# Token halves, earlier gathers and a split last product in a gated attention and expert block

### Which function is being tuned?

```python
x1 = x + tanh(g_xattn) * attention(layernorm(x), ctx)      # relu features, normalised, then @ Wo + bo
h  = layernorm(x1)
shared = ln(silu(h @ sw1.T + sb1) * (h @ sw2.T + sb2)) @ sw3.T + sb3
x_moe = h[index_b, index_t]                                # 512 rows
shared_scores = sigmoid(x_moe @ sg_w.T + sg_b)
expert_scores = sigmoid(x_moe @ eg_w.T + eg_b)
e = argmax(expert_scores + exp_bias)
weights = softmax([shared_scores, expert_scores[e]])
z = ln(silu(x_moe @ ew1[e].T + eb1[e]) * (x_moe @ ew2[e].T + eb2[e]))
row = shared[index] * weights[0] + (z @ ew3[e].T + eb3[e]) * weights[1]
out = x1 + tanh(g_ffn) * shared.at[index_b, index_t].set(row)
```

### Which lines change?

The split of the attention rows goes by token halves instead of by channel chunks, and the projection waits for one half at a time. The low part of the first shared z moves from GpSimd to VectorE, the second gather goes ahead of the second scale, VectorE takes the statistics of the gathered rows ahead of the first shared output, and their last tile has a semaphore of its own. The transposes of the gathered rows go by tile. Two groups of fillers shrink from 10 to 4 and from 10 to 2. On GpSimd the third masked low part comes ahead of the last scale. The fourth transpose of z goes inside the third down product, and the last down product goes by output halves, the second into another bank.

```diff
             def out_proj(b, dsts):
-                pe.wait_ge(aT_ready, 2 * b + 2)
                 for n, dst in enumerate(dsts):
+                    pe.wait_ge(aT_ready, 2 * b + 1 + n)
...
-            keep_busy(10)
+            keep_busy(4)
             out_proj(NB - 1, (bank[2], bank[3]))
...
             z_t(2)
-            keep_busy(10)
-            pe.wait_ge(xgn_ready, 1)
-            for k in range(KD):
-                transposes(xgn, bank[k], k, pe_xgt)
+            keep_busy(2)
+            for t in range(MT):
+                pe.wait_ge(xgn_ready, t + 1)
+                for k in range(KD):
+                    last = pe.transpose(bank[k][:, t * P:(t + 1) * P], xgn[:, t, k * P:(k + 1) * P], ident_sb[:])
+                    if t == MT - 1:
+                        last.then_inc(pe_xgt, 1)
             keep_busy(6)
...
             def expert_down(t):
                 pe.wait_ge(zTm_ready, t + 1)
-                pe.wait_ge(zTml_ready, t + 1)
+                if t < MT - 1:
+                    pe.wait_ge(zTml_ready, t + 1)
...
+                if t == MT - 1:
+                    expert_down_last(t)
+                    return
                 for j in range(EP):
                     last = mm3(down_bank[t % 2][:], cut(zTm2, ALL, t % 2, j), cut(ew2, ALL, KD * EP + j), j == 0, j == EP - 1)
+                    if t == MT - 2 and j == 0:
+                        z_expert_t(MT - 1)
                 last.then_inc(pe_ym, 1)
+            def expert_down_last(t):
+                for r in range(2):
+                    dst = halves((down_bank[t % 2], bank[0])[r])[:, r, :]
+                    cols_ = slice(r * D, r * D + D)
+                    if r == 0:
+                        for j in range(EP):
+                            hi = zTm2[0][:, t % 2, j]
+                            pe.matmul(dst, hi, ew2[0][:, KD * EP + j, cols_], start=(j == 0), stop=False)
+                            pe.matmul(dst, hi, ew2[1][:, KD * EP + j, cols_], start=False, stop=False)
+                        pe.wait_ge(zTml_ready, t + 1)
+                        for j in range(EP):
+                            last = pe.matmul(dst, zTm2[1][:, t % 2, j], ew2[0][:, KD * EP + j, cols_], start=False,
+                                             stop=(j == EP - 1))
+                    else:
+                        pe.wait_ge(h_step, 2 * EP * MT)
+                        for j in range(EP):
+                            last = mm3(dst, cut(zTm2, ALL, t % 2, j), cut(ew2, ALL, KD * EP + j, cols_), j == 0, j == EP - 1)
+                    last.then_inc(pe_ym, 1)
...
-            z_expert_t(3)
             expert_down(2)
             expert_down(3)
...
-            def output_hi(b, c):
-                act.wait_ge(at_ready, T * b + T)
-                act.activation(aT2[0][:, c, :], at[:, c, :], ACT.Copy).then_inc(aT_hi, 1)
+            def output_hi(b, n):
+                act.wait_ge(at_ready, T * b + 2 * n + 2)
+                half = slice(2 * n * P, 2 * n * P + 2 * P)
+                act.activation(aT2[0][:, :, half], at[:, :, half], ACT.Copy).then_inc(aT_hi, 1)
...
             def gathered_norm():
                 for t in range(MT):
-                    last = act.activation(xgn[:, t, :], xg[:, t, :], ACT.Identity, bias=nrg[:, t:t + 1], scale=rsg[:, t:t + 1])
-                last.then_inc(xgn_ready, 1)
+                    act.activation(xgn[:, t, :], xg[:, t, :], ACT.Identity, bias=nrg[:, t:t + 1], scale=rsg[:, t:t + 1])\
+                       .then_inc(xgn_ready, 1)
...
             def output_lo(b):
-                for c in range(KD):
-                    dve.wait_ge(aT_hi, 2 * b + c + 1)
-                    low(aT2[1][:, c, :], at[:, c, :], aT2[0][:, c, :], aT_ready)
+                for n in range(2):
+                    dve.wait_ge(aT_hi, 2 * b + n + 1)
+                    half = slice(2 * n * P, 2 * n * P + 2 * P)
+                    low(aT2[1][:, :, half], at[:, :, half], aT2[0][:, :, half], aT_ready)
...
             swiglu(1)
             swiglu_stats(1)
+            dve.wait_ge(z_hi, 1)
+            low(zT2[0][1], z_full[0], zT2[0][0], zT_ready)
             swiglu(2)
             swiglu_stats(2)
             rows_lo(NB + 3)
-            shared_out(0, 2)
-            dve.wait_ge(xg_in, 16 * MT)
+            dve.wait_ge(xg_in, 16 * (MT - 1))
             for t in range(MT):
+                if t == MT - 1:
+                    dve.wait_ge(xg_last, 16)
                 last = dve.bn_stats(stg[:, t, :], xg[:, t, :])
...
+            shared_out(0, 2)
             swiglu(3)
...
             gather_x1(0)
-            z_low(0)
+            gather_x1(1)
             rs3_pow(1)
-            for t in range(1, MT):
-                gather_x1(t)
+            gather_x1(2)
+            gather_x1(3)
             rs3_pow(2)
...
             z_expert_low(2)
+            masked_low(2)
             expert_scale(3)
-            masked_low(2)
             z_expert_low(3)
             masked_low(3)
```

More of the change, by code:

```diff
@@ L262, in flamingo_block @@
         ebw_ready = sem("ebw_ready")
+        xg_last = sem("xg_last")
         y_step, xg_full = sem("y_step"), sem("xg_full")
@@ L1367, in combine @@
                 dve.wait_ge(y_step, t + 1)
-                dve.scalar_tensor_tensor(fin[:, t, :], halves(b)[:, 1, :], cwp[:, t, 1:2], base[:, t, :],
+                if t == MT - 1:
+                    dve.wait_ge(pe_ym, MT + 1)
+                dve.scalar_tensor_tensor(fin[:, t, :], halves(bank[0] if t == MT - 1 else b)[:, 1, :], cwp[:, t, 1:2], base[:, t, :],
                                          ALU.mult, ALU.add).then_inc(fin_ready, 1)
@@ L1526, in gather_x1 @@
                 pool.indirect_dma_start(xg[:, t, :], None, scratch_x1, bass.IndirectOffsetOnAxis(ap=gidx[:, t:t + 1], axis=0))\
-                    .then_inc(xg_in, 16)
+                    .then_inc(xg_last if t == MT - 1 else xg_in, 16)
             def norm_x1(n):
```

### What did one profiled run look like?

How to read it: one execution, slowest core, us unless ns; L and a number is a source line. 1 busy time by engine, 2 the same in 40 slices (tenths; PEclk the granted TensorE clock), 3 DMA queues, 4 the chain that set the end, 5 groups by cost and what they waited for, 6 DMA issues and landing times.

```text
span 197.5 us, 5228 instructions
## 1 busy us (share of the span) xinstructions
PE 178.9 (91%) x2052; PEld 137.3 (70%) x2052; DVE 133.2 (67%) x354; ACT 104.3 (53%) x207; POOL 117.6 (60%) x152
## 2 busy tenths in 40 slices
PE   7879899989999999999997889989799999999870
PEld 5677565869577885778865678979577568676550
DVE  5777688398653956538565589597684667988860
ACT  4437696183762657626574456774864755222200
POOL 1021888998899658990049197777320227666771
PEclk9999999999999999999999999999969999999998
DMA  6999520073008500090110003023200303011011
GB/s 166 291 361 361 189 106 3 0 251 126 3 2 276 201 0 0 0 265 0 66 42 3 3 0 106 27 74 115 84 24 0 109 0 108 0 53 56 0 63 45
DMA packets 12113, 17.68 MB, mean 90 GB/s; under 512 B 1192, under 2 KB 9512, under 8 KB 12096
## 3 DMA queue, kind: packets, MB, share of 16 engines
q1 hardware_dynamic: 11200, 15.77, 24.4%
q0 software_dynamic: 608, 1.58, 2.6%
q10 hardware_dynamic: 288, 0.12, 0.2%
HBM read 11.17 MB, written 4.72 MB: 80 GB/s over the span
## 4 chain that ended last, share of the span: by engine, by line
PE 55%; DVE 20%; ACT 6%; POOL 6%; DMA 5%; issue 5%; SPq 1%; DVEq 0%; POOLq 0%; ACTq 0%
PE bank L368 11%; PE bank L370 10%; PE bank L369 9%; DVE at L1328 4%; PE bank L425 4%; PE bank L445 4%; PE bank L450 3%; DMA xs<-in_x 3%; PE bank L434 3%; PE bank L382 2%; PE bank L417 2%; DVE ctx_lo L1012 2%; DVE xnT_lo L1012 2%; DMA qf<-scratch_x,gidx 2%; DVE at L1144 1%
## 5 line engine op out<-in xcount | busy, mean ns | idle before, releaser
L785 ACT ACTIVATE kf<-bank 128x512 f32<-128x512 f32 x24 | 12.6, 601 | 9.2 <-PE bank L417 9.2
L791 ACT ACTIVATE qf<-bank,cols_sb 128x512 f32<-128x512 f32 x24 | 14.7, 687 | 5.0 <-PE bank L425 5.0
L1445 POOL TENSOR_TENSOR ews_lo<-ew_st,ews_hi 128x512 fp32r<-128x512 f32 x12 | 15.1, 1284 | 1.3 <-ACT ews_hi L802 0.8
L1328 DVE SCALAR_TENSOR_TENSOR at<-bank,oh,at 128x256 f32<-128x256 f32 x28 | 13.5, 484 | 2.6 <-PE bank L370 1.1
L1431 POOL TENSOR_SCALAR xn<-xs,nm_cur,rs_cur 128x256 f32<-128x256 f32 x8 | 5.3, 677 | 15.4 <-PE bank L382 15.4
L368 PE MATMUL bank<-ews_hi,kT_hi 128*128 128x512 f32 x32 | 13.9, 433 | 0.2 <-DVE kT_lo L1012 0.2
L370 PE MATMUL bank<-ews_lo,kT_hi 128*128 128x512 f32 x32 | 13.1, 410 | 0.0
L369 PE MATMUL bank<-ews_hi,kT_lo 128*128 128x512 f32 x32 | 13.1, 410 | 0.0
L774 ACT ACTIVATE ctx_hi<-at 128x512 fp32r<-128x512 f32 x8 | 4.6, 623 | 15.0 <-DVE at L1144 15.0
L1519 POOL TENSOR_TENSOR ctx_lo<-kTf,ctx_hi 128x512 fp32r<-128x512 f32 x4 | 5.2, 1294 | 11.2 <-ACT ctx_hi L896 11.1
L368 PE MATMUL bank<-wo_hi,ctx_hi 128*128 128x256 f32 x32 | 9.4, 294 | 1.6 <-DVE ctx_lo L1012 1.6
(11 more groups left out here) (243 smaller groups left out, 610.2 us busy)
## 6 DMA issues: line engine op xcount, KB each, us to landing
ew_st<-in_ew SPq DMA_DIRECT2D x4, 768.0 KB, 4.7
scratch_x<-xs SPq DMA_DIRECT2D x4, 512.0 KB, 4.2
out<-kf SPq DMA_DIRECT2D x4, 512.0 KB, 3.0
ctx_sb<-in_ctx_t SPq DMA_DIRECT2D x3, 512.0 KB, 6.5
xs<-in_x SPq DMA_DIRECT2D x1, 1536.0 KB, 12.2
x_cur<-xs SPq DMA_DIRECT2D x3, 512.0 KB, 6.8
ctx_sb<-in_ctx_t SPq DMA_DIRECT2D x2, 256.0 KB, 4.7
xs<-in_x SPq DMA_DIRECT2D x1, 512.0 KB, 6.7
```

The lines of the kernel that those rows point to most:

```text
L785: act.activation(kf_flat[:, j * 512:j * 512 + 512], bank[2 + g][:], ACT.Relu).then_inc(kf_act, 1)
L791: act.activation(qf[:, j, :], bank[2 + g][:], ACT.Relu, bias=col(C_BF)).then_inc(qf_act, 1)
L1328: last = dve.scalar_tensor_tensor(acc, halves(bank[j])[:, r, :], oh[:, t, u:u + 1], addend, ALU.mult, ALU.add)
L1445: pool.tensor_tensor(ew2[1][:, b * ECB + n, :], ew_st[:, n, :], ew2[0][:, b * ECB + n, :].bitcast(F32), ALU.subtract).then_inc(ew_lo, 1)
```

### What were the times without the change?

| | |
|---|---|
| median of 3 runs | 197.41 us (197.38 to 198.17) |
| profiled execution | 199.38 us, span 197.5 us |
| busy: PE, VectorE, ScalarE, GpSimd | 178.9, 133.2, 104.3, 117.6 us |
| granted TensorE clock, mean over the span | 0.987 |
| chain that ended last | PE 55%, DVE 20%, ACT 6%, POOL 6%, DMA 5% |

### Faster or slower?

The edit saved 1.2% of the run time.

The change takes the kernel from 197.88 us to 196.27 us (medians of 10 runs each). The ratio that leaves disturbed runs out is 0.9882, 95% interval [0.9852, 0.9912]: about 1.2% faster. The profiled execution took 195.66 us, with a span of 193.5 us and a granted clock of 0.993.

The account below looks back on a forecast made before the run. From 113 to 158 us one chain, from output projection through gathers to expert matmuls, was taken to bound the kernel. Chain 1.9 plus tail 0.5 gave 2.4 us, so 197.4 - 2.4 = 195.0 us, range 193.5 to 196.5.

Parts of the forecast that it names:

- the chain up to the expert products: Output projection, residual, gathers, norm and transposes before the expert matmuls: forecast 1.9 us earlier, counted against 140.44.
- the tail: Last 10 us: third masked low stops holding the third down product, last product goes by halves; forecast gain 0.5 us.
- the halves at the last batch: Last batch's attention rows: projection starts about 1.3 us earlier on tokens 0 to 255, x1 and its store about 0.8.
- The norm of the gathered rows: ScalarE's norm behind the last gather (138.32, 2.08 us): can follow the gather's 2.1 us, ScalarE being free by about 136.2.
- the last gather: Issued at 131.37, landing 3.15 us later: forecast to move 0.8 + 1.3 = 2.1 us.
- The 0.2 us taken off for the transposes: Transposes by tile, before the expert products: TensorE held until about 138.2 us, both banks finishing together, so 1.9 us counted.
- In the loop no gain: Attention rows by halves in the loop's projections: TensorE has other work there, so no gain.
- the series of four scatters: End of kernel: GpSimd issues four scatters in series, so halves remove more wait than usable; 0.5 us counted.
- the delay of the scale: Tail on GpSimd: the third masked low (1.15 us) no longer holds the third down product, but delays the last scale.
- the half clock at the start of the expert products: Stretch at clock 0.50 for 2.8 us with TensorE busy throughout: said to cost about 1.4 us.
- 193.6 us: Forecast time if the tighter sequence avoids the half-clock stretch, which costs about 1.4 us.
- 199.6: Slow case: 14 fillers fewer keep about 12 us of expert matmuls at half clock, losing 4.6 us more.

### Why was the prediction right on the time and wrong on its parts?

The prediction was 195.0 us, a gain of 2.4 us, in a range of 193.5 to 196.5. The changed kernel measured 196.27 us against 197.88: 1.6 us less by the medians, 1.2% or 2.3 us by the ratio of the comparison. The time lies in the range and the direction is right. But the forecast added 1.9 us for the chain up to the expert products and 0.5 us for the tail, and the traces give 0.90 us for a wait in the loop, 2.63 us for that chain, a loss of 0.27 us in a new wait behind it, and a loss of 0.86 us in the tail. Both sums are 2.4 us, because the errors (+0.90, +0.73, -0.27, -1.36) cancelled: that is luck.

- **The main cause of the gain** is the earlier gathers and gate chain. With these edits alone, the first expert product came 2.39 us earlier after the last batch's attention rows, and the kernel took 196.04 us against 198.09 for the kernel before. The prediction priced the earlier gathers and the transposes by tile together at 1.9 us, including 0.8 us from the halves at the last batch. All of it together measured 2.63 us.
- **The norm of the gathered rows moved 2.07 us, but not by the sum that forecast 2.1.** The prediction moved the last gather by 2.1 us and let its landing and the norm follow. Counted from the last batch's attention rows, the last gather went out 1.83 us earlier. It took 3.88 us to land instead of 3.15, so that it landed only 1.10 us earlier. The other 0.97 us came behind the landing, where VectorE had the statistics of one tile left instead of four (0.43 us instead of 1.41), a part of the change that the prediction did not price. No run tests the edits of this chain one by one.
- **The 0.2 us taken off for the transposes did not come.** The prediction said that TensorE would not be free for them before about 138.2 us; in fact another 0.56 us came on top of the norm's 2.07. ScalarE's copy of the transposed rows starts 2.39 us earlier than before, counted from the last batch's attention rows, and the first expert product follows it after 3.03 us (137.81 to 140.84) instead of 3.27 (141.14 to 144.41).
- **The halves at the last batch** gave 0.58 us by themselves, not 0.8. The residual did come about 0.8 us earlier, but the first gather stands behind a row of work on GpSimd (norm rows, low parts, two scales) and moved 0.60 us. With gathers and gate already forward, the halves add 0.06 to 0.27 us.
- **"In the loop no gain" was the first wrong step.** It holds for the later passes of the loop, where TensorE has other work until the low parts are ready. In the first pass TensorE waited 0.83 us for them, as VectorE's two low parts took 2.71 us beside GpSimd's bias work, against 1.71 us a pass later and 1.29 us in the third pass, with GpSimd idle. With the halves alone that wait is gone, and the projection comes 0.90 us earlier.
- **The tail was the second wrong step: forecast to gain 0.5 us, it lost 0.86.** From the third tile's statistics to the last scatter it took 17.88 us before and 18.74 us after. Three edits act there.
  - The last down product by halves gains 0.43 us alone, near the 0.5 forecast, but not for the reason given. The prediction held that the series of four scatters would use up the gain; with the halves alone in the tail the last scatter still waited 0.82 us on VectorE, where scatters in series start 0.30 us apart.
  - The third masked low (GpSimd's low half of the masked expert rows) ahead of the last scale costs 0.39 us, as VectorE's product beside it took 1.26 us instead of 0.29 and the last scale stands behind both. It was to stop holding the third down product. That product then waited for VectorE to leave its bank instead, and started no earlier.
  - The fourth transpose inside the third down product costs 0.89 us. Its input was ready, but in TensorE's program it stands behind the product's first three matmuls, and these had to wait: for the masked low with the old order on GpSimd, for VectorE in the changed kernel.

  The prediction named the delay of the scale and did not subtract it, and it did not price the transpose at all. With only the halves kept in the tail, the kernel took 194.15 us against 195.62 for the changed one in the same series.
- **A new wait of about 0.3 us.** The second shared down product comes so early that it waits for GpSimd's low part of z (141.28, 1.31 us). With the halves alone it took 29.41 us from the first expert product to the third tile's statistics, with the whole change 29.68 us.
- **The clock was rightly left out of the sum, but for a wrong reason.** The prediction tied the half clock at the start of the expert products to the tighter sequence and to the fillers: avoided, 193.6 us; with 14 fillers fewer and about 12 us at half clock, 199.6. No trace has a row for the 12 us; in the three traces with a fall there it lasted about 3 us. The traces show it fall in one kernel with 2 fillers ahead of the gate and hold in another with 10, and the same kernel does both: 12 of the 22 executions of the kernel before whose clock is listed and 6 of 14 of the changed one had a mean clock of 0.991 or less. At half clock the stretch behind the first expert product took about 1.2 us longer with the same code (30.84 to 30.89 us against 29.67 to 29.70), and the executions of these two kernels were 1.1 to 1.2 us longer. The 193.6 also subtracts the half clock from 197.4 us, a time near that of the executions without it (197.57). The Trainium skill (TensorE: Matmul & The Clock Gate, Part 1) says of the start of a kernel that the same kernel can show different numbers of slow matmuls from run to run. These lists show such a difference in the middle of a kernel; that it has the same cause is not shown. No run here shows whether more or fewer fillers change how often it happens.

Against the 2.4 us that the traces give at equal clock, the executions at the higher clock give 197.57 - 195.51 = 2.1 us. The 0.3 us between the two was not traced; the start of the kernel alone varies by up to 0.8 us (the first product with the denominators starts between 38.13 and 38.96 us in the eight traces). The two profiled executions differ by 4.0 us of span, in part because the one before had the fall of the clock at the expert products and the one after had not.

### What carries over to other kernels?

Price every reordering on an engine from both ends: what the moved instruction no longer waits for, and what now waits behind it, including the wait of whatever stands just ahead. A transpose whose input is ready does not belong behind a matmul that still waits. When a wait is taken away, look for the one that ends next: here the third down product met VectorE's. Read the passes of a loop one by one when other engines do different work in each. And before subtracting two profiles, compare their clocks by stretch, and cut the traces at fixed events: here one pair of profiles would have said 4 us for a change worth about 2.

### What was not expected of the hardware?

VectorE's product of two tensors in on-chip memory took 1.26 us beside one GpSimd product of 1.16 us, and 0.29 us without it: it ended just behind the other, as if it had waited for all of it. VectorE's selections, which read a matmul's result, took 0.49 to 0.50 us each, also beside GpSimd's additions. The Trainium skill (GPSIMD Engine Reference, Specifications) says that the two engines share their SBUF interfaces and that VectorE instructions with two SBUF inputs contend; the trace agrees, with the product's 0.97 us added.

The last gather took 3.6 to 4.1 us to land in all six traces with the earlier gathers, against 2.8 to 3.2 us in the two without them. Why was not traced.
